# A decoder layer on one core: a new issue order on all engines, a separate semaphore for the Q and K biases, and identity transposes in the waits of both ends

## The chip, the cores and the metric

The kernel runs on one NeuronCore of one Trainium2 chip. The metric is the device time of one execution in microseconds (us). Five engines work side by side, each through its own instruction queue in the order written: TensorE (PE; its weight loads are shown apart as PEld), VectorE (DVE), ScalarE (ACT), GpSimd (POOL), and SyncE (SP), which here only issues DMAs. They meet at semaphores.

## The reference, cut to what matters

`x` is 64 batches of 256 tokens of 256 features, in float32; `ctx` is 64 batches of 77 rows of 256.

```python
# three post-norm blocks, E = 256, 16 heads of 16
a = causal_softmax((x@Wq.T+bq) @ (x@Wk.T+bk).T / 4) @ (x@Wv.T+bv)   # per head
h1 = layernorm(x  + a @ Wp.T + bp)
h2 = layernorm(h1 + softmax(h1 @ ctx.T + causal mask) @ ctx)        # 77 keys
scale = max(mean(|Wf|), 1e-5)
out = layernorm(h2 + h2 @ (scale * clip(round(Wf / scale), -1, 1)).T)
```

## The kernel before, in words

**Pairs and stages.** The 64 batches go through as 32 pairs of two (512 tokens). A pair passes three stages. The *head* transposes x (`XT`), computes Q and K (`QK`, four groups of six 512-column matmuls, since each operand is split into a high and a low part and three products are summed), splits Q and K into bfloat16 parts (`QK_HI` on ACT, `QK_REST` on DVE, `QK_MID` on ACT, `QK_COPY` and `QK_LOW` on POOL), copies these by DMA into two stacks that have a head's parts as rows (`STACK`, on SP), finds the row maxima of the scores (24 units, `MAX` on PE at L1005, a reduction on DVE at L740, two small additions on POOL, a transpose `MT` on PE at L923, a copy `MT_READ` on ACT and a DMA `MROW` that puts the maxima into the stack), and computes V (`V`, two groups of twelve matmuls). The *main* stage has 24 slots: each computes scores minus maxima (PE, L982), their exponential (ACT, L581) and a causal select (POOL, L422). Eight groups of 16 matmuls (`AV`, L912) multiply by V, four transposes (`Y`, DVE) and divisions (`DIV`, POOL) follow. The *tail* transposes the result (`YNT` on DVE, copies `YNT_HI` on ACT and `YNT_LO` on POOL), projects it (`PROJ`), normalises (`STATS` and `AGGR` on DVE, `POW` on POOL, `NORM` on ACT, L501), transposes h1 (`H1T`, L893), computes the 77-key attention (`SCORE` L872, `SCORE_MAX`, `SOFTMAX` L528, `PT` L878, `PT_READ` L533, `XAV` L885, `XAV_READ`), normalises again, transposes h2 (`H2T`, L893, with `H2T_HI` on ACT and `H2T_LO` on DVE), multiplies by the ternary weights (`FFN`, L836, and `FFN_READ` on DVE), normalises a third time and stores.

**The order of work.** In an iteration the engines work on up to four pairs: the main stage of pair p, the head of pair p+1, the tail of p-1 and the late tail of p-2. Time in an iteration is counted in 24 slots of four quarters. A table for each kind of work says at which quarter of which slot each engine issues it; 24 and more means the same place in the next iteration. The tables only order the instructions in each engine's queue: an engine that is ahead goes on, one that is behind waits. `ST` and the exponentials stand at whole slots, the `MAX` units half a slot later (`LEAD` = 9.5).

**Both ends.** Iteration -1 has a head alone. In it the weights are transposed on PE too (`first_xT`, `first_qk`), and `bias_row` makes one row of the two output biases by ten matmuls (L818, L821). That row is copied by DVE behind the first `Y` of pair 0 and then added to x. The last two iterations have the tail of pair 31 alone, next to the late tail of pair 30. PE's instructions that the waits of both ends touch are `XT`, `QK` and `MAX` of pair 0, and `H1T`, `SCORE`, `PT`, `XAV`, `H2T` and `FFN` of pair 31.

**Semaphores at the start.** SP issues the loads in this order: x of pair 0, Wq, Wk, bq, bk, Wv, Wp, Wf, the V bias in eight pieces, the output bias, the masks. PE's transposes of Wq and Wk wait for one semaphore that counts four loads:

```python
WQK_IN, W_IN = 16 * 4, 16 * 12
...
pe.wait_ge(wqk_in.sem, WQK_IN)
transpose_weights(0, w_raw[:, 0])
```

Of the kernel before, what the change touches and what calls it, by code (L numbers as in the profile page):

```python
# [12 lines left out]
P = 128  # L13
# [22 lines left out]
def decoder_layer(nc, x, ctx_in, wq, bq, wk, bk, wv, bv, wp, bp, wf, out):  # L36
    B, S, E = x.shape
    C = ctx_in.shape[1]
    NP = B // PB
# [13 lines left out]
    with ExitStack() as ctx:  # L53
# [109 lines left out]
        WQK_IN, W_IN = 16 * 4, 16 * 12  # L163
        wqk_in = Signal("wqk_in", 1, WQK_IN)
# [61 lines left out]
        def max_unit(p, t, main, head):  # L226
# [4 lines left out]
            if n < SLOTS:  # L231
# [4 lines left out]
        MT_SLOT = {21.25: 0, 27.5: 1, 33: 2, 40: 3}  # L236
        MT_READ_SLOT = {21: 0, 27: 1, 32.25: 2, 39.25: 3}
        MROW_SLOT = {20.25: 0, 28.75: 1, 29.75: 2, 33.75: 3}
        AV_SLOT = {4.25: (0, 0), 7: (0, 1), 13: (1, 0), 13.75: (1, 1), 17.25: (2, 0), 17.75: (2, 1),
                   22.25: (3, 0), 24.5: (3, 1)}  # L240
        Y_SLOT = {7.75: 0, 13.75: 1, 17.5: 2, 25.25: 3}
        DIV_SLOT = {9: 0, 17.25: 1, 18.75: 2, 24.75: 3}
        YNT_SLOT = {28.25: 0, 30.25: 1}
        YNT_HI_SLOT = {29.75: 0, 30.25: 1}
        YNT_LO_SLOT = {28.5: 0, 29.25: 1}
        STACK_SLOT = {6: (0, 0), 7.5: (0, 1), 7.75: (1, 1), 14.5: (1, 0), 19.75: (2, 1), 23: (2, 0),
                      26.75: (3, 0), 28.75: (3, 1)}
        X_SLOT = {7.5: 0}
        RES_SLOT = {1.5: 0}
        BIAS_SLOT = {3.75: 0}  # L250
        XT_SLOT = {1.75: 0, 4: 1}
        XT_HI_SLOT = {1.25: 0, 3.5: 1}
        XT_LO_SLOT = {2: 0, 4.25: 1}
        QK_SLOT = {6.5: (0, 0), 9: (0, 1), 11.75: (1, 0), 13: (1, 1)}
        QK_HI_SLOT = {6.75: (0, 0), 8.75: (0, 1), 11.25: (1, 0), 16.75: (1, 1)}
        QK_REST_SLOT = {7.25: (0, 0), 9.5: (0, 1), 10.75: (1, 0), 15.75: (1, 1)}
        QK_MID_SLOT = {7.75: (0, 0), 9.5: (0, 1), 13: (1, 0), 17: (1, 1)}
        QK_COPY_SLOT = {5.5: (0, 0), 8.5: (0, 1), 15.5: (1, 0), 18.25: (1, 1)}
        QK_LOW_SLOT = {8: (0, 0), 9.5: (0, 1), 11.75: (1, 0), 17.75: (1, 1)}
        V_SLOT = {21.25: 0, 23.5: 1}  # L260
        V_READ_SLOT = {22.75: 0, 24: 1}
        PROJ_SLOT = {8: 0, 9.5: 1}
        PROJ_READ_SLOT = {9.25: 0, 9.75: 1}
        CTXT_SLOT = {11.75: 0}
        CTXT_READ_SLOT = {11.75: 0}
        STATS_SLOT = {9.5: (0, 0), 10.5: (0, 1), 20.5: (1, 0), 21: (1, 1), 33: (2, 0), 36.5: (2, 1)}
        AGGR_SLOT = {10.5: 0, 21.5: 1, 38.75: 2}
        POW_SLOT = {11.5: 0, 22.75: 1, 39.5: 2}
        NORM_SLOT = {13: (0, 0), 13.75: (0, 1), 23.5: (1, 0), 27: (1, 1), 42.5: (2, 0), 43.5: (2, 1)}
        H1T_SLOT = {14.25: 0, 15: 1}  # L270
        H1T_READ_SLOT = {14.5: 0, 15: 1}
        SCORE_SLOT = {17: 0}
        SCORE_MAX_SLOT = {16.25: 0}
# [5 lines left out]
        XAV_READ_SLOT = {20: 0, 20.5: 1}  # L279
# [4 lines left out]
        FFN_READ_SLOT = {31: 0, 31.25: 1}  # L284
        STORE_SLOT = {40: 0, 46.5: 1}
# [17 lines left out]
        def _(sp):  # L303
# [4 lines left out]
            with nc.allow_non_contiguous_dma(reason="biases by partition"):  # L308
                for i, b in enumerate((bq, bk)):
                    sp.dma_start(bqk[:, i, :], b.rearrange("(c p) -> p c", p=P)).then_inc(wqk_in.sem, 16)  # L310
                for i, w in enumerate((wv, wp, wf)):
                    sp.dma_start(w_raw[:, 2 + i], w.rearrange("(c p) e -> p c e", p=P)).then_inc(w_in.sem, 16)
                bv_rows = bv.rearrange("(c r j d) -> r j d c", r=2, j=4, d=DH)
                for j in range(4):
                    for r in range(2):
                        at = HW * j + DH * r
                        sp.dma_start(bv_col[at:at + DH, :], bv_rows[r, j]).then_inc(w_in.sem, 16)
            sp.dma_start(bp_row[:, :], bp.rearrange("(a e) -> a e", a=1)).then_inc(w_in.sem, 16)
            sp.wait_ge(cst, CONSTANTS)
            for i, first in enumerate((KROWS + 2, KROWS)):  # L320
                sp.dma_start(stack[i][first:P, :, :].rearrange("p h (t c) -> p (h t) c", c=P),
                             mask_rows[i][first:P, :].unsqueeze(1).to_broadcast([P - first, HEADS * KT, P]))\
                    .then_inc(mask_in, 16)

# [15 lines left out]
            def iteration(p, load=False, head=False, main=False, tail=False, late=False):  # L340
                for t in STEPS:
# [9 lines left out]
                    for pair, a in heads_at(p, t, main, head):  # L351
                        if a in MROW_SLOT:
                            q = MROW_SLOT[a]
                            need_apart(sp, mT_ok, pair, q + 1)
                            sp.dma_start(stack[0][KROWS:KROWS + 2, 4 * q:4 * q + 4, :], negmax_t[:, :])\
                                .then_inc(mrow_in[q].sem, 16)
                        if a in STACK_SLOT:
                            copy_stack(*STACK_SLOT[a], pair)
# [130 lines left out]
        def _(act):  # L489
# [49 lines left out]
            def prepare(pair, a):  # L539
# [229 lines left out]
        def _(pe):  # L769
# [18 lines left out]

            def first_xT(c):

                if c == 0:
                    pe.wait_ge(wqk_in.sem, WQK_IN)
                    transpose_weights(0, w_raw[:, 0])
                    transpose_weights(1, w_raw[:, 1])

            def first_qk(n):

                if n == 2:
# [24 lines left out]
            def after_attention(pair, a):  # L823
                if a in H2T_SLOT:
                    b = H2T_SLOT[a]
                    need(pe, norm_ok[1], pair, b + 1)
                    transpose_batch(h2, b).then_inc(mm_h2T.sem, 1)
                if a in FFN_SLOT:
                    b = FFN_SLOT[a]
                    need(pe, h2T_lo_ok, pair, b + 1)  # L830
# [37 lines left out]
                if a in SCORE_SLOT:  # L868
                    need(pe, h1T_ok, pair, 2)
# [5 lines left out]
                if a in PT_SLOT:  # L875
                    need(pe, p2_ok, pair, 1)
# [3 lines left out]
                if a in XAV_SLOT:  # L880
                    b = XAV_SLOT[a]
                    need(pe, p2T_ok, pair, 1)
# [14 lines left out]
            def attend(pair, q, b):  # L897
# [18 lines left out]
                last.then_inc(mm_av.sem, 1)  # L916

            def prepare(pair, a):
# [6 lines left out]
                if a in XT_SLOT:  # L925
                    c = XT_SLOT[a]
                    if c == 0:
# [24 lines left out]
                if a in V_SLOT:  # L952
# [89 lines left out]
```

## Time and profile before

| what | us |
|---|---|
| runs: median of 3 (lowest to highest) | 1404.13 (1401.76 to 1405.38) |
| the profiled execution's own time | 1407.16 |
| its span, first to last instruction | 1405.4 |

The profile is of one execution. Busy time is what the hardware profiler records for an engine; ends of matmuls are modelled and hold their way through the array, so a group of short matmuls can look busy while PE waits briefly. Idle time before an instruction is put down to what released it. The granted clock of PE is 1.00 at 2.4 GHz and 0.50 at 1.2 GHz.

### The profile page before, as it was taken

The page shows a single profiled execution, that of the slowest core. Times are in us where ns is not written, and L with a number is a line of the kernel's source. Part 1 is how long each engine was busy: PE and PEld are TensorE (multiplying, and loading weights), DVE is VectorE, ACT ScalarE, POOL GpSimd, SP SyncE. Part 2 cuts the span into 40 slices and gives each one's busy share as a digit, 9 for nine tenths or more (in the row PEclk, how much of TensorE's full clock was granted, in tenths as well). Part 3 has the DMA queues.
Part 4 walks back from the last instruction along what each step waited for, and adds up shares of the span by engine and source line. Part 5 has one row for each costly group of instructions (what it writes and reads, how often), then busy time and mean ns, then how long its engine had stood idle before and what let it go on. Part 6 is the DMA issues. An engine that isn't in the chain of part 4 may idle for free.

```text
span 1405.4 us, 39137 instructions
## 1 busy us (share of the span) xinstructions
PE 1318.1 (94%) x13984; PEld 1053.3 (75%) x13984; DVE 1186.5 (84%) x2743; ACT 1063.6 (76%) x2182; POOL 1035.6 (74%) x1736
## 2 busy tenths in 40 slices
PE   5889999999999999999999999999999999999964
PEld 3668778777777777777777777777778777777743
DVE  4568889989888989888898988889898888889853
ACT  3467887877887787788778778878877887777653
POOL 4477778877777887777778777778877777877641
PEclk8999999999999999999999999999999999999995
DMA  6554655555565555556555555655554565555400
GB/s 142 96 99 80 125 115 104 102 114 110 97 127 110 107 101 116 99 107 126 111 107 102 116 92 115 125 107 103 110 116 92 115 121 112 98 108 99 87 21 30
DMA packets 166386, 146.27 MB, mean 104 GB/s; under 512 B 27888, under 2 KB 166193, under 8 KB 166193
## 3 DMA queue, kind: packets, MB, share of 16 engines
q1 hardware_dynamic: 166193, 143.77, 52.3%
q8 instruction: 112, 1.84, 0.5%
q14 instruction: 81, 0.66, 0.1%
HBM read 23.14 MB, written 16.78 MB: 28 GB/s over the span
## 4 chain that ended last, share of the span: by engine, by line
PE 73%; SPq 6%; DVE 5%; ACT 5%; DMA 5%; POOL 3%; issue 3%; ACTq 0%; POOLq 0%; DVEq 0%
PE ps_head L775 19%; PE ps_max L1005 10%; PE ps_av L912 10%; PE ps_st L982 9%; PE ps_tail L775 7%; SPq L337 4%; PE ps_tail L836 4%; DMA stack<-parts 3%; PE ps_tail L872 3%; PE ps_tail L885 3%; PE ps_tail L893 3%; ACT p L528 2%; PE ps_tail L878 1%; DVE y_raw L747 1%; PE ps_head L933 1%
## 5 line engine op out<-in xcount | busy, mean ns | idle before, releaser
L740 DVE TENSOR_REDUCE rowmax<-ps_max 128x2 f32<-128x512 f32 (+1 forms) x768 | 510.1, 682 | 103.7 <-PE ps_max L1005 100.8
L581 ACT ACTIVATE probs<-ps_st 128x512 f32<-128x512 f32 x768 | 440.3, 591 | 91.1 <-PE ps_st L982 89.7
L422 POOL TENSOR_SCALAR_AFFINE_SELECT probs<-probs 128x256 f32<-128x256 f32 (+1 forms) x768 | 363.0, 484 | 163.4 <-ACT probs L581 159.6
L1005 PE MATMUL ps_max<-stack 128*128 128x128 bf16 (+1 forms) x3072 | 305.9, 221 | 22.3 <-issue 9.8
L982 PE MATMUL ps_st<-stack 98*128 98x256 bf16 (+1 forms) x2048 | 297.5, 247 | 2.9 <-ACT probs L581 2.0
L1005 PEld LDWEIGHTS ps_max<-stack 128*128 128x128 bf16 (+1 forms) x3072 | 208.5, 98 | 91.1 <-issue 48.7
L912 PE MATMUL ps_av<-probs,v_ext 128*32 128x256 f32 (+1 forms) x4096 | 220.3, 333 | 5.5 <-POOL probs L422 3.9
L912 PEld LDWEIGHTS ps_av<-probs,v_ext 128*32 128x32 f32 x4096 | 107.5, 109 | 90.2 <-POOL probs L422 22.5
L449 POOL TENSOR_TENSOR parts<-rest,parts 128x512 bf16<-128x512 f32 x128 | 148.6, 1161 | 34.6 <-ACT parts L549 33.6
L982 PEld LDWEIGHTS ps_st<-stack 98*128 98x128 bf16 x2048 | 145.6, 98 | 30.4 <-issue 14.4
L443 POOL COPY parts<-parts 128x1024 bf16<-128x1024 bf16 x128 | 132.9, 1038 | 42.4 <-ACT parts L564 42.4
L501 ACT ACTIVATE h<-h,shift,rstd 128x256 f32<-128x256 f32 x256 | 135.9, 598 | 31.7 <-POOL shift L482 31.7
L549 ACT ACTIVATE parts<-rest 128x1024 bf16<-128x1024 f32 x128 | 135.7, 1060 | 30.6 <-DVE rest L720 30.6
L479 POOL TENSOR_TENSOR rstd<-vareps,neg_half 128x4 f32<-128x4 f32 (+1 forms) x99 | 99.0, 1000 | 46.8 <-DVE negmean L648 46.8
L564 ACT ACTIVATE parts<-ps_head,bqk 128x512 bf16<-128x512 f32 x128 | 87.2, 681 | 61.2 <-PE ps_head L775 60.1
L720 DVE SCALAR_TENSOR_TENSOR rest<-ps_head,bqk,parts 128x512 f32<-128x512 f32 x128 | 95.5, 746 | 32.4 <-ACT parts L564 30.6
L775 PE MATMUL ps_head<-xT_hi,wT_hi 128*128 128x512 f32 x256 | 113.6, 444 | 4.5 <-DVE rest L720 2.8
L775 PE MATMUL ps_head<-xT_lo,wT_hi 128*128 128x512 f32 x256 | 102.9, 402 | 0.0
L775 PE MATMUL ps_head<-xT_hi,wT_lo 128*128 128x512 f32 x256 | 102.8, 402 | 0.0
L457 POOL TENSOR_TENSOR y_div<-y_raw,rden 128x256 f32<-128x256 f32 x128 | 79.4, 620 | 30.3 <-DVE rden L753 30.3
L747 DVE STREAM_TRANSPOSE y_raw<-ps_av 128x512 f32<-128x512 f32 x128 | 91.1, 712 | 11.9 <-PE ps_av L912 4.1
L463 POOL TENSOR_TENSOR ynT_lo<-ynT,ynT_hi 128x512 fp32r<-128x512 f32 x64 | 82.6, 1290 | 24.0 <-ACT ynT_hi L588 24.0
(110 smaller groups left out, 2833.1 us busy)
## 6 DMA issues: line engine op xcount, KB each, us to landing
stack<-parts SPq DMA_DIRECT2D x1024, 96.0 KB, 2.8
xt<-in_x SPq DMA_DIRECT2D x32, 512.0 KB, 4.4
out<-o_sb SPq DMA_DIRECT2D x64, 256.0 KB, 2.1
ctx_sb<-in_ctx SPq DMA_DIRECT2D x32, 154.0 KB
stack<-zero_rows SPq DMA_DIRECT2D x128, 8.0 KB
stack<-negmax_t SPq DMA_DIRECT2D x128, 8.0 KB
stack<-mask_rows SPq DMA_DIRECT2D x1, 512.0 KB, 8.8
stack<-mask_rows SPq DMA_DIRECT2D x1, 480.0 KB, 6.4
```

What stands on the lines that cost most here:

```text
L422: pool.affine_select(out=part, in_=part, compare_op=ALU.is_ge, fill=0.0, base=0, pattern=[[0, n], [1, P]], channel_multiplier=-1)\
L443: pool.tensor_copy(parts[i][:, c, HI_COPIES[i], :], parts[i][:, c, HI[i]:HI[i] + 1, :].to_broadcast([P, 2, TOK]))\
L449: pool.tensor_tensor(out=parts[i][:, c, LOW[i], :], in0=rest[:, i, :], in1=parts[i][:, c, MID[i], :], op=ALU.subtract)\
L501: last = act.activation(z[:, k, :], z[:, k, :], ACT.Identity, bias=shift[:, ln, k:k + 1], scale=rstd[:, ln, k:k + 1])
L549: act.activation(parts[i][:, c, MIDS[i], :], rest[:, i:i + 1, :].to_broadcast([P, 2, TOK]), ACT.Copy).then_inc(mid_ok.sem, 1)
L581: act.activation(probs[:, q % 2, s % 6, :], ps_st[s % 2][:, :], ACT.Exp, scale=SCALE).then_inc(exp_ok.sem, 1)
L740: dve.tensor_reduce(out, ps_max[n % 2][:, :].rearrange("p (j c) -> p j c", c=cols), axis=AX.X, op=ALU.max, negate=True).then_inc(max_ok.se ...
L747: dve.transpose(y_raw[:, q % 2].rearrange("p k r -> p (k r)"), ps_av[:, :])\
L775: last = pe.matmul(dst, a(c), m(c), start=(n == 0), stop=(n == 3 * chunks - 1))
L912: last = pe.matmul(ps_av[HW * j:HW * j + HW, b * S + kb * P:b * S + S], v_ext[:, T * b + kb, 4 * q + j, :], pr, start=(kb == 0), stop=(kb ...
L982: last = pe.matmul(ps_st[s % 2][:, at:at + queries.stop - queries.start], stack[1][0:KROWS + 2, h, keys], stack[0][0:KROWS + 2, h, queries ...
L1005: last = pe.matmul(ps_max[n % 2][:, P * j:P * j + P], stack[0][0:depth, h, queries], stack[1][0:depth, h, keys], start=True, stop=True)
```

## The change

Four things are changed. (1) Nearly all entries of the order tables are new; the kinds of work and their count are the same. (2) The loads of bq and bk count on a semaphore `bqk_in` of their own, and ACT waits for it ahead of the first `QK_HI` of pair 0. (3) `bias_row` moves from behind the second `V` of pair 0 to behind the second `AV` of pair 0. (4) `fill(n)` issues n transposes of the identity into a bank of PSUM that is free there, with no semaphore, ahead of waits of pair 0 and pair 31. The first `MROW` of pair 0 is also issued by name ahead of `STACK` (2, 1).

```diff
-        WQK_IN, W_IN = 16 * 4, 16 * 12
-        wqk_in = Signal("wqk_in", 1, WQK_IN)
+        WQK_IN, BQK_IN, W_IN = 16 * 2, 16 * 2, 16 * 12
+        wqk_in, bqk_in = Signal("wqk_in", 1, WQK_IN), Signal("bqk_in", 1, BQK_IN)
...
-        MT_SLOT = {21.25: 0, 27.5: 1, 33: 2, 40: 3}
+        MT_SLOT = {21.5: 0, 27.5: 1, 33.75: 2, 38.25: 3}
...
-        AV_SLOT = {4.25: (0, 0), 7: (0, 1), 13: (1, 0), 13.75: (1, 1), 17.25: (2, 0), 17.75: (2, 1),
-                   22.25: (3, 0), 24.5: (3, 1)}
+        AV_SLOT = {4.5: (0, 0), 7.75: (0, 1), 13: (1, 0), 13.25: (1, 1), 18.75: (2, 0), 19.5: (2, 1),
+                   22.75: (3, 0), 24.25: (3, 1)}
...
-        YNT_SLOT = {28.25: 0, 30.25: 1}
-        YNT_HI_SLOT = {29.75: 0, 30.25: 1}
+        YNT_SLOT = {20.75: 0, 26: 1}
+        YNT_HI_SLOT = {22.25: 0, 29.25: 1}
...
-        XT_SLOT = {1.75: 0, 4: 1}
+        XT_SLOT = {4.25: 0, 5.5: 1}
...
-        QK_SLOT = {6.5: (0, 0), 9: (0, 1), 11.75: (1, 0), 13: (1, 1)}
+        QK_SLOT = {8.25: (0, 0), 10: (0, 1), 11.25: (1, 0), 14: (1, 1)}
...
-        V_SLOT = {21.25: 0, 23.5: 1}
-        V_READ_SLOT = {22.75: 0, 24: 1}
+        V_SLOT = {23.25: 0, 25.5: 1}
+        V_READ_SLOT = {23.75: 0, 26.25: 1}
...
-        NORM_SLOT = {13: (0, 0), 13.75: (0, 1), 23.5: (1, 0), 27: (1, 1), 42.5: (2, 0), 43.5: (2, 1)}
+        NORM_SLOT = {13: (0, 0), 13.5: (0, 1), 25: (1, 0), 25.25: (1, 1), 45.5: (2, 0), 47.5: (2, 1)}
...
-        SOFTMAX_SLOT = {17.25: 0}
-        PT_SLOT = {18: 0}
-        PT_READ_SLOT = {18.25: 0}
+        SOFTMAX_SLOT = {17.5: 0}
+        PT_SLOT = {19.75: 0}
+        PT_READ_SLOT = {19.75: 0}
...
-        XAV_SLOT = {20.25: 0, 20.75: 1}
+        XAV_SLOT = {21: 0, 21.5: 1}
...
-        H2T_SLOT = {24.75: 0, 28.75: 1}
-        H2T_HI_SLOT = {24: 0, 29.25: 1}
-        H2T_LO_SLOT = {25.75: 0, 29.75: 1}
-        FFN_SLOT = {29.75: 0, 30.5: 1}
+        H2T_SLOT = {27: 0, 27.25: 1}
+        H2T_HI_SLOT = {26.5: 0, 28.5: 1}
+        H2T_LO_SLOT = {28.25: 0, 28.5: 1}
+        FFN_SLOT = {28.5: 0, 29.5: 1}
...
+                    if pair == 0 and (c, i) == (0, 0):
+                        act.wait_ge(bqk_in.sem, BQK_IN)
...
+            def fill(n):
+
+                for _ in range(n):
+                    pe.transpose(ps_max[0][:, 0:P], ident[:, :], ident[:, :])
...
                 if a in H2T_SLOT:
                     b = H2T_SLOT[a]
+                    if pair == NP - 1:
+                        fill(16 if b == 0 else 6)
                     need(pe, norm_ok[1], pair, b + 1)
...
                 if a in FFN_SLOT:
                     b = FFN_SLOT[a]
+                    if pair == NP - 1:
+                        fill(3)
                     need(pe, h2T_lo_ok, pair, b + 1)
...
                 if a in H1T_SLOT:
                     b = H1T_SLOT[a]
+                    if pair == NP - 1:
+                        fill(10 if b == 0 else 3)
...
                 if a in PT_SLOT:
+                    if pair == NP - 1:
+                        fill(8)
                     need(pe, p2_ok, pair, 1)
...
                 last.then_inc(mm_av.sem, 1)
+                if pair == 0 and (q, b) == (0, 1):
+                    bias_row()
...
                     c = XT_SLOT[a]
+                    if pair == 0 and c == 0:
+                        fill(7)
...
                     last.then_inc(mm_v.sem, 1)
-                    if pair == 0 and b == 1:
-                        bias_row()
...
                         if pair == 0 and n == 0:
+                            fill(10)
                             pe.wait_ge(mask_in, 32)
```

Further turns stand behind the second `XT` of pair 0 (5) and behind its first `QK` (6), and three each ahead of `SCORE` and of both `XAV` of pair 31.

## Rows read from the trace of the kernel before

**Rows 1.** The page: span, busy time by engine, granted clock in 40 slices

```profile
span 1405.4 us, 39137 instructions
...
PE 1318.1 (94%) x13984; PEld 1053.3 (75%) x13984; DVE 1186.5 (84%) x2743; ACT 1063.6 (76%) x2182; POOL 1035.6 (74%) x1736
...
PEclk8999999999999999999999999999999999999995
```

**Rows 2.** Stretches: length, busy PE, PEld, DVE, ACT, POOL, clock, DMA share, GB/s

```profile
90.00:1330.00 1240.00, 1209.16 (x13108) 971.21 (x13109) 1102.14 (x2544) 990.01 (x2039) 965.53 (x1596) 1.00 0.55 108
...
45.00:90.00 45.00, 37.75 (x418) 27.15 (x417) 28.00 (x47) 27.45 (x51) 27.89 (x51) 0.96 0.54 98
```

**Rows 3.** The line of the exponentials: ns least/median/most, first and last start

```profile
L581 ACT ACTIVATE probs<-ps_st x768: 569/592/645, 46.1 to 1353.2; 128x512 f32<-128x512 f32 x192
```

**Rows 4.** PEld's waits from 120 to 1320 us: us in all, times, longest

```profile
PEld ps_max L1005 <- issue: 43.2, 157, 1.2
PEld ps_av L912 <- POOL probs L422: 16.9, 85, 0.2
PEld ps_tail L878 <- ACT p L528: 15.4, 29, 0.5
PEld ps_av L923 <- POOL negmax L438: 14.0, 40, 0.5
PEld ps_max L1005 <- DMA stack<-parts: 12.6, 23, 1.6
```

**Rows 5.** The line of the loads of Wq and Wk

```profile
L307 SPq DMA_DIRECT2D w_raw<-in_L_attn_Wk x1: 469/469/469, 1.8 to 1.8; - x1
...
DMA to landing us min/median/max: 4.2/4.2/4.3
```

**Rows 6.** The chain from 0 to 50 us: start, us, what

```profile
2.87 5.86 DMA bqk<-in_L_attn_bk
...
13.11 2.91 PE ps_head L775 x6
...
41.92 1.50 PE ps_head L775 x12
43.42 1.73 PE ps_tail L818 x8
45.14 0.62 PE ps_tail L821 x2
```

**Rows 7.** The chain from 0 to 120 us: a later QK group

```profile
63.88 1.67 PE ps_head L775 x6
```

**Rows 8.** The chain from 1350 us to the end

```profile
1357.79 0.60 ACT h2T_hi L537
1358.39 0.98 ACT h L501 x2
...
1359.42 1.13 PE ps_tail L893 x4
...
1361.80 0.71 DVE ynT L758
...
1372.51 1.06 PE ps_tail L893 x4
...
1374.24 3.71 PE ps_tail L872 x16
...
1394.44 2.92 PE ps_tail L836 x16
```

**Rows 9.** The chain from 1325 us to the end, tail of pair 30

```profile
1342.41 2.02 PE ps_tail L872 x16
...
1347.01 0.68 PE ps_tail L878 x4
```

**Rows 10.** Two stretches with the granted clock (columns as in rows 2)

```profile
74.00:78.00 4.00, 2.24 (x13) 2.05 (x14) 1.48 (x3) 1.37 (x4) 3.35 (x8) 0.69 0.61 102
...
1374.00:1378.00 4.00, 3.69 (x16) 3.48 (x16) 0.03 (x1) 0.19 (x1) 0.00 (x0) 0.50 0.00 0
```

More of the change, by code:

```diff
@@ new lines, in decoder_layer @@
+        STACK_SLOT = {13.25: (0, 0), 17: (0, 1), 17.25: (1, 1), 19.5: (1, 0), 20: (2, 0), 20.75: (2, 1),
+                      21.75: (3, 0), 31: (3, 1)}
+        X_SLOT = {14: 0}
+        RES_SLOT = {6: 0}
+        BIAS_SLOT = {3.5: 0}
+        XT_SLOT = {4.25: 0, 5.5: 1}
+        XT_HI_SLOT = {3.5: 0, 5.25: 1}
+        XT_LO_SLOT = {4.5: 0, 5.5: 1}
+        QK_SLOT = {8.25: (0, 0), 10: (0, 1), 11.25: (1, 0), 14: (1, 1)}
+        QK_HI_SLOT = {8.5: (0, 0), 10.5: (0, 1), 11.5: (1, 0), 14: (1, 1)}
@@ new lines, in decoder_layer @@
+        QK_REST_SLOT = {7.75: (0, 0), 10.25: (0, 1), 12.25: (1, 0), 15.5: (1, 1)}
+        QK_MID_SLOT = {9.5: (0, 0), 10.75: (0, 1), 15.5: (1, 0), 20: (1, 1)}
+        QK_COPY_SLOT = {9: (0, 0), 10: (0, 1), 15: (1, 0), 20.25: (1, 1)}
+        QK_LOW_SLOT = {9.75: (0, 0), 10: (0, 1), 17: (1, 0), 20.75: (1, 1)}
+        V_SLOT = {23.25: 0, 25.5: 1}
+        V_READ_SLOT = {23.75: 0, 26.25: 1}
+        PROJ_SLOT = {9.25: 0, 10.25: 1}
+        PROJ_READ_SLOT = {9.25: 0, 10.25: 1}
+        CTXT_SLOT = {10.75: 0}
@@ new lines, in decoder_layer @@
+        CTXT_READ_SLOT = {10.75: 0}
+        STATS_SLOT = {10: (0, 0), 10.75: (0, 1), 22: (1, 0), 22.25: (1, 1), 32.75: (2, 0), 35.25: (2, 1)}
+        AGGR_SLOT = {10.75: 0, 22.25: 1, 38.25: 2}
+        POW_SLOT = {11.25: 0, 23.75: 1, 40.5: 2}
+        NORM_SLOT = {13: (0, 0), 13.5: (0, 1), 25: (1, 0), 25.25: (1, 1), 45.5: (2, 0), 47.5: (2, 1)}
+        H1T_SLOT = {14: 0, 14.25: 1}
+        H1T_READ_SLOT = {14.25: 0, 14.75: 1}
+        SCORE_SLOT = {16.75: 0}
+        SCORE_MAX_SLOT = {16.75: 0}
@@ L309, in _ @@
                 for i, b in enumerate((bq, bk)):
-                    sp.dma_start(bqk[:, i, :], b.rearrange("(c p) -> p c", p=P)).then_inc(wqk_in.sem, 16)
+                    sp.dma_start(bqk[:, i, :], b.rearrange("(c p) -> p c", p=P)).then_inc(bqk_in.sem, 16)
                 for i, w in enumerate((wv, wp, wf)):
@@ L323, in _, with row_of_maxima @@
                     .then_inc(mask_in, 16)
+            def row_of_maxima(q, pair):
+                need_apart(sp, mT_ok, pair, q + 1)
+                sp.dma_start(stack[0][KROWS:KROWS + 2, 4 * q:4 * q + 4, :], negmax_t[:, :])\
+                    .then_inc(mrow_in[q].sem, 16)
             def copy_stack(q, i, pair):
@@ L351, in iteration @@
                     for pair, a in heads_at(p, t, main, head):
[L352 to L356, printed above, removed]
+                        if a in MROW_SLOT and not (pair == 0 and MROW_SLOT[a] == 0):
+                            row_of_maxima(MROW_SLOT[a], pair)
                         if a in STACK_SLOT:
+                            if pair == 0 and STACK_SLOT[a] == (2, 1):
+                                row_of_maxima(0, 0)
                             copy_stack(*STACK_SLOT[a], pair)
@@ L794, in first_xT @@
                     transpose_weights(1, w_raw[:, 1])
+                else:
+                    fill(5)
             def first_qk(n):
-                if n == 2:
+                if n == 1:
+                    fill(6)
+                elif n == 2:
                     pe.wait_ge(vcst, 4)
@@ L868, in after_attention @@
                 if a in SCORE_SLOT:
+                    if pair == NP - 1:
+                        fill(3)
                     need(pe, h1T_ok, pair, 2)
@@ L875, in after_attention @@
                 if a in PT_SLOT:
+                    if pair == NP - 1:
+                        fill(8)
                     need(pe, p2_ok, pair, 1)
@@ L881, in after_attention @@
                     b = XAV_SLOT[a]
+                    if pair == NP - 1:
+                        fill(3)
                     need(pe, p2T_ok, pair, 1)
```

39 lines of the change are left out of this document (8 added, 31 removed).

## The prediction

> **What bounds the kernel now.** I read the page first, then the stretches, then PE's waits, then the chain at both ends. The page shows PE busy for 94% of 1405.4 us, DVE 84%, ACT and POOL about three quarters [rows 1]. The stretches show where the rest lies: from 90 to 1330 us PE is busy 1209 of 1240 us at a granted clock of 1.00, while from 45 to 90 us it idles 45.00 - 37.75 = 7.25 us [rows 2]. So there are three parts. The exponentials start at 46.1 us and the last one at 1353.2 us, 768 of them [rows 3], so one iteration of 24 takes (1353.2 - 46.1) / 767 x 24 = 40.9 us; ahead of that lies a start of 46 us, behind it an end of 1405.4 - 1353.2 = 52 us.
>
> In the middle PE looks saturated, but the weight loads show what the modelled ends hide. Between 120 and 1320 us (1200 / 40.9 = 29.3 iterations) they waited 16.9 us for the select, 15.4 for the softmax, 14.0 for the split maxima and 12.6 for the stacks' DMAs [rows 4]: 46.3 us, or 1.58 an iteration, for three producers that a better order could put earlier, and 0.43 for DMAs. The 43.2 us put down to "issue" name nothing that an order moves; I count no gain there. The middle can thus gain about 2 us of 40.9 an iteration at most, and lose without such a limit. Both ends are chains of single instructions, where each microsecond taken off the chain counts.
>
> **The change, part by part: the start.** The transposes of Wq and Wk wait for bk, whose DMA ran 2.87 + 5.86 = 8.73 us [rows 6]. Wk was issued at 1.8 and needs 4.2 to 4.3 us to land, so it is in at 6.1 us [rows 5]. With the biases on their own semaphore the transposes start 8.7 - 6.1 = 2.6 us sooner. The new wait on ACT costs nothing: it stands ahead of the first `QK_HI`, behind a QK group that began at 13.11 and even 2.6 us sooner and at the upper clock ends past 12, when bk has been in for 3 us [rows 6]. Bounds 2.0 to 2.6; I take -2.6.
>
> The first QK group takes 2.91 us for six matmuls [rows 6], a later one 1.67 [rows 7]: the lower clock level costs 1.24 us a group. Two groups run so there. The turns of the identity ahead of them (7, 5 and 6) give PE work from about 3 us on. If the clock has risen by then, they save up to 2.5 us; if not, nothing. I take -1.2.
>
> The ten turns ahead of the first `MAX` unit can stand on the chain. Four transposes take 1.06 us at the lower level [rows 8] and 0.68 at the upper [rows 9], drain included, so ten cost 1.7 to 2.7 us, or nothing if `MAX` would wait for the stack's DMA anyway. I take +1.2, because the drain is paid once.
>
> The second V group (1.50 us) and `bias_row` (1.73 + 0.62) lie on the chain ahead of the first score slot [rows 6]; both leave it, 3.85 us. They come back in iteration 0, where PE idles 7.25 us in 45 [rows 2], so between nothing and all of it returns. There is a new wait too: DVE's copy of the bias row stands right behind the first `Y`, and `bias_row` now starts only when that `Y` may start, so DVE waits up to 2.35 - 0.7 = 1.6 us, with reductions and the `QK_REST` of pair 1 queued behind. Bounds -3.85 to +1.6; I take -2.0. Putting the first `MROW` ahead of `STACK` (2, 1) by name changes nothing: the new table has it there anyway, with nothing of SP's between. The start sums to -2.6 - 1.2 + 1.2 - 2.0 = -4.6 us (-9 to +2).
>
> **The end.** In the last tail, `YNT` of the second half starts at 1361.80, because DVE first does `H2T_LO` of pair 30, which comes late: ACT copies the first half (0.60), then normalises the second (0.98), then PE transposes it (1.13) [rows 8]. The new order has both halves normalised together and both transposed together, and on DVE `YNT` stands ahead of `H2T_LO`. From the first transpose's end at 1357.8 the path is the second transpose (1.13), its copy (about 0.60) and `YNT_HI` (a copy of the same size): 1360.1 instead of 1361.80 + 0.71 + 0.60 = 1363.1. I take -3.0 (0 to -4).
>
> At the end the clock is at the lower level: 0.50 from 1374 to 1378 us [rows 10]. Seven PE groups of the chain lie in that stretch, the first of 1.06 us at 1372.51, the last of 2.92 at 1394.44, in all 14.9 us; the sixteen `SCORE` matmuls take 3.71 there [rows 8] and 2.02 for pair 30 [rows 9], a ratio of 0.54. At the upper level the seven would take 8.1 us, 6.8 less; I count at most 6.2, since DVE paces the second `XAV`. The turns fill only part of each wait, so I take half, -3.1 (0 to -6.2). What they could delay (three turns ahead of the second `XAV` and `FFN`, at most 0.8 us each) is hidden by DVE's 0.9 us reads of the first halves; without that cover +1.5. The end sums to -6.1 us (-10 to +1.5).
>
> **The middle.** `PT` goes from 0.75 slots behind `SOFTMAX` to 2.25: that can end its wait, 15.4 / 29.3 = 0.53 us an iteration. The third quad's two `AV` groups go 1.5 and 1.75 slots later against the same select: part of 0.58. `MT` of the second quad keeps its place, but V and both `H2T` now stand between it and its last `MAX` unit: 0.48 [rows 4]. Against this stand three tighter places. `XAV` follows `PT` by 1.25 slots instead of 2.25, and the way there is `PT` 0.68 [rows 9], a copy of about 0.60 [rows 8] and an exponential of 0.59 [rows 3], 1.9 us against 1.25 x 1.70 = 2.1: from 0 to 1.2 us, I take 0.35. The second `FFN` follows a packed row on ACT: two normalisations (0.98 each), three exponentials, four copies and a short one, 2.0 + 1.8 + 2.4 + 0.3 = 6.5 us, then `H2T_LO` of about 0.7, while PE has V, two `H2T`, two `XT`, one `AV`, one `FFN` and nine short groups to issue, about 7 us by the same rows: from 0 to 1.3 us, I take 0.6. The second quad's second `AV` stands half a slot nearer to its select, and `AV` of the fourth a quarter: 0.3. Sum -1.58 + 0.35 + 0.6 + 0.3 = -0.33; as an estimate -0.3 us an iteration, over 30 full ones -9 us. SP's DMAs keep their order around the stacks; I count nothing for them, and up to 0.43 either way.
>
> **The sum.** -4.6 - 6.1 - 9 = -19.7 us. From the profiled execution's 1407.16 us (its span and 1.8 us around it) that is 1387.5; the runs' median, 1404.13, lies 3.0 us lower, so I forecast 1404.1 - 19.7 = 1384.4 us.
>
> **A rule against the turns.** Between 74 and 78 us the clock was 0.69, though PE had been at work before and was busy 2.24 of 4 us [rows 10]: partly filled waits do not always keep it up. The Trainium skill ("TensorE: Matmul & The Clock Gate", "A second HAM failure mode: psum-queue depth-cycling") says that short idle times between groups of matmuls are enough to make the clock swing between its levels. By that rule the turns would give back nothing; this stretch agrees, and only the run can show it for the ends.
>
> **The rivals.**
> 1. The clock stays low in both ends, the rest as above: 1384.4 + 1.2 + 3.1 = 1388.7. For it speaks the stretch from 74 us; against it that the turns take the longest waits.
> 2. The new order is worth nothing in the middle, the ends as summed: 1404.1 - 10.7 = 1393.4. For it: the relief of 1.58 is met by new waits that I could only bound.
> 3. The middle gains most of the three waits, 1.2 to 1.6 us an iteration, and no new wait comes: 1404.1 - 10.7 - 36 to 48 = 1345 to 1357; half as much would be 1370. For it: nothing else holds PE there. Against it: the tighter places.
> 4. The other side: the second `FFN` waits for ACT's packed row in every iteration, 1.3 us, and PE's other waits move instead of ending, by 0.5 us less: 30 x 0.8 = 24, so 1404.1 - 10.7 + 24 = 1417. It decides from 0.5 us an iteration on, where it eats both ends' gain and 0.3%.
> 5. The change does not do what it says: moved work returns in full, the turns cost what they give, the middle stays, and only the biases' 2.6 us are left: 1401.5.
>
> **How the numbers follow.** Forecast 0.33, rivals 0.20, 0.20, 0.10, 0.13, 0.04. Faster by over 0.3% (4.2 us, about what this kernel's runs can tell from no change) means under 1399.9: the forecast and rivals 1 to 3, less 0.04 for their upper bounds: 0.79. Rival 5 and that 0.04 lie within 0.3%: 0.08. Slower: 0.13. Leaving out rival 4 and the far half of rival 3 leaves 1362 to 1406; the likeliest case alone would be 1376 to 1393.
>
> **What would show it.** In the changed profile the transposes of Wq should start near 6.2 us, the first exponential near 39 to 42, and the iteration should be near 40.6 us. PEld's waits for the softmax and the split maxima should be nearly gone, with a wait of the second `FFN` (L836) for DVE's `H2T_LO`, or of `XAV` for its copy, in their place. At the end `YNT_HI` should end near 7 us behind the start of the last exponential instead of 10, and `SCORE` take nearer 2.0 than 3.7 us. An iteration above 41.4 us makes the prediction wrong whatever the ends do; one under 40 makes the forecast's middle wrong.

## The result, and the profile after

The changed kernel takes 1357.76 us in the median of 4 runs (1356.17 to 1359.47), the kernel before 1402.95 beside it: a ratio of 0.967 (95% interval 0.9645 to 0.9694), 45 us or 3.3% faster. The forecast was 1384.4, its range 1362 to 1406: the sign was right, the size was not. The profiled execution of after took 1358.16 us with a span of 1356.3, so the two spans differ by 1405.4 - 1356.3 = 49.1 us. The profiled execution of before lies 4.2 us above the median of its runs (1407.16 against 1402.95), so the traces differ by some 4 us more than the medians.

The page of after, for [rows 1]:

```profile
span 1356.3 us, 39309 instructions
...
PE 1295.0 (95%) x14070; PEld 1054.0 (78%) x14070; DVE 1182.7 (87%) x2743; ACT 1061.0 (78%) x2182; POOL 1035.0 (76%) x1736
...
PEclk9999999999999999999999999999999999999989
```

The line of the exponentials in after, for [rows 3]:

```profile
L587 ACT ACTIVATE probs<-ps_st x768: 568/590/610, 37.4 to 1311.1; 128x512 f32<-128x512 f32 x192
```

Two stretches of after (columns as in [rows 2]):

```profile
45.00:90.00 45.00, 37.48 (x389) 26.46 (x386) 27.23 (x46) 24.93 (x45) 29.68 (x51) 0.92 0.50 93
...
1321.00:1352.00 31.00, 19.38 (x149) 17.07 (x148) 17.08 (x63) 11.62 (x28) 6.09 (x13) 0.99 0.05 17
```

The exponentials split the 49.1 us. The first one starts 8.7 us sooner (46.1 to 37.4), the first iteration takes 3.5 us more (37.24 to 40.74), all later exponentials together 36.9 us less, and from the last one's start to the end it is 7.0 us less (52.2 to 45.2). So the start gave 5.2 (forecast 4.6), the end 7.0 (forecast 6.1) and the middle 36.9 (forecast 9): a mean iteration went from 40.90 to 39.85 us, and the last pair's own 23 exponentials, without heads beside them, from 36.98 to 32.82. The mean over all exponentials has both in it; over the thirty full iterations alone it is 41.10 and 40.00.

PEld's waits in after, from 120 to 1290 us (us in all, times, longest), for [rows 4]:

```profile
PEld ps_max L1035 <- issue: 39.7, 115, 1.4
PEld ps_max L1035 <- DVE rowmax L746: 17.1, 58, 0.4
...
PEld ps_av L939 <- POOL probs L426: 6.4, 30, 0.2
PEld ps_tail L912 <- ACT p2T L537: 5.9, 21, 0.3
...
PEld ps_st L1011 <- ACT probs L587: 5.6, 28, 0.2
PEld ps_max L1035 <- DMA stack<-parts: 2.5, 8, 0.6
...
PEld ps_tail L855 <- DVE h2T_lo L661: 0.2, 1, 0.2
```

Three rows of before, from the same window, that [rows 4] does not have:

```profile
PEld ps_max L1005 <- DVE rowmax L740: 6.9, 35, 0.2
...
PEld ps_head L775 <- DVE rest L720: 5.6, 28, 0.3
PEld ps_head L775 <- ACT v_ext L570: 4.7, 29, 0.2
```

The softmax and the split maxima are gone from the list, the select keeps 6.4 of some 17 us [rows 4], and `QK`'s and V's waits, which I had not counted, are gone too. All but one of the select's waits left stand at the second quad's first `AV`, whose slot is the same in both tables. New are `XAV` behind its copy (5.9) and `ST` behind an exponential (5.6); the reductions hold PE for 10 us more; the second `FFN` waits 0.2 us in all.

### The profile page after: what moved, and what is told of

Same layout as the page of the kernel before. It is cut to its first block, busy times and chain, and to the rows that moved or that the text cites. A ratio compares the mean times of both kernels' runs of the same rounds, so it can differ in the third digit from the quotient of the medians.

```text
span 1356.3 us, 39309 instructions
## 1 busy us (share of the span) xinstructions
PE 1295.0 (95%) x14070; PEld 1054.0 (78%) x14070; DVE 1182.7 (87%) x2743; ACT 1061.0 (78%) x2182; POOL 1035.0 (76%) x1736
## 3 DMA queue, kind: packets, MB, share of 16 engines
q8 instruction: 112, 1.84, 0.5%
## 4 chain that ended last, share of the span: by engine, by line
PE 85%; DVE 4%; SPq 3%; DMA 3%; issue 2%; ACT 2%; POOL 1%; ACTq 0%; POOLq 0%; DVEq 0%
PE ps_head L781 20%; PE ps_av L939 13%; PE ps_max L1035 13%; PE ps_st L1011 11%; PE ps_tail L781 6%; PE ps_tail L855 5%; PE ps_tail L912 5%; PE ps_tail L920 4%; PE ps_tail L895 3%; DMA stack<-parts 3%; SPq L342 2%; PE ps_head L964 2%; DVE rowmax L746 2%; PE ps_tail L903 1%; DVE bnst L704 1%
## 5 line engine op out<-in xcount | busy, mean ns | idle before, releaser
L746 DVE TENSOR_REDUCE rowmax<-ps_max 128x2 f32<-128x512 f32 (+1 forms) x768 | 504.7, 678 | 61.0 <-PE ps_max L1035 59.4
L1035 PEld LDWEIGHTS ps_max<-stack 128*128 128x128 bf16 (+1 forms) x3072 | 210.6, 98 | 92.1 <-issue 46.1
L939 PE MATMUL ps_av<-probs,v_ext 128*32 128x256 f32 (+1 forms) x4096 | 214.2, 333 | 3.6 <-POOL probs L426 2.6
L704 DVE BATCH_NORM_STATS2 bnst<-h 128x6 f32<-128x256 f32 x256 | 92.6, 416 | 0.1
```

The lines of the kernel that those rows point to most:

```text
L704: last = dve.bn_stats(bnst[:, ln, k, :], ln_tiles[ln][:, k, :])
L746: dve.tensor_reduce(out, ps_max[n % 2][:, :].rearrange("p (j c) -> p j c", c=cols), axis=AX.X, op=ALU.max, negate=True).then_inc(max_ok.se ...
L939: last = pe.matmul(ps_av[HW * j:HW * j + HW, b * S + kb * P:b * S + S], v_ext[:, T * b + kb, 4 * q + j, :], pr, start=(kb == 0), stop=(kb ...
L1035: last = pe.matmul(ps_max[n % 2][:, P * j:P * j + P], stack[0][0:depth, h, queries], stack[1][0:depth, h, keys], start=True, stop=True)
```

## The experiments

Each kernel ran beside the kernel before on the same chip; medians of 4 runs or more, ratios to before with 95% intervals. The runs of after stand in another session than those of the experiments, and the median of before moved by up to 3 us between sessions; differences to after are good to about that. "Gap" is the time from the start of the PE instruction ahead to the start of the one named, less the spacing that such instructions have within a group, as a mean over 22 iterations.

**The order and the ends, each alone.** `e1` has the new tables with the old start and end; `e2` the old tables with the biases apart, the bias row later and the turns.

> The new tables alone: no turns of the identity, the biases on the old semaphore, the bias row behind the second V. Theory A (the middle carries the change: 1.2 us an iteration, about 37 us of the 45): ratio to before 0.970 to 0.974, iteration near 39.9 us, first exponential near 43 us. Theory B (the clock that the turns keep up, and the shorter start, carry a good part): ratio 0.98 or higher, with an iteration above 40.3 us.

> The old tables with the other three edits: biases apart, bias row behind the second AV of pair 0, turns in the waits. Theory A: 7 to 12 us less than before (2.6 from the biases, up to 2.5 from the clock at the start, up to 6 from the clock at the end), ratio 0.991 to 0.995, the iteration unchanged at 40.9 us. Theory B: 20 us or more, ratio 0.986 or lower.

`e1`: 1369.54 us, 0.9751 (0.9723 to 0.9779). `e2`: 1408.93 us, 1.0033 (1.0012 to 1.0053). The order alone carries 35 of the 45 us: in its trace an iteration takes 40.11 us and the end 50.7, and the first exponential, which theory A had near 43 us, is already at 38.82:

```profile
L581 ACT ACTIVATE probs<-ps_st x768: 567/590/607, 38.8 to 1320.6; 128x512 f32<-128x512 f32 x192
```

The ends alone bring less than in after (first exponential at 39.86 instead of 46.13, the end 49.7 instead of 52.2), and the middle takes it back, which neither theory had: iteration 0, where the bias row now stands, is 4.1 us longer, the thirty full ones 0.38 us each. In a trace of `e2` PE waits longer for the copies of the stacks (23.7 us instead of 11.0). SP's queue shows one such place:

```profile
362.59 0.38 SPq L367 DMA_DIRECT2D out<-o_sb  x1
363.08 3.52 SPq L342 DMA_DIRECT2D stack<-parts  x4
366.65 0.69 SPq L327 DMA_DIRECT2D stack<-negmax_t  x1
...
368.95 2.60 SPq L342 DMA_DIRECT2D stack<-parts  x4
```

Four copies take 2.6 us to issue and here 3.5, and what stands behind them on SP is issued later by as much. From 100 to 1300 us, 58 of `e2`'s issues take over 0.9 us instead of 0.60, in before 30. The section on the hardware comes back to them. The two parts do not add up: 35 us faster and 4 us slower alone, 45 us faster together.

**The relieved waits, put back one at a time** into the kernel after: `e3` has `PT` 1.5 slots earlier, `e4` the third quad's `AV` 1.5 and 1.75 slots earlier, `e15` the second V group 1.5 slots earlier.

```diff
-        PT_SLOT = {19.75: 0}
+        PT_SLOT = {18.25: 0}                                          (e3)
-        ... 18.75: (2, 0), 19.5: (2, 1), ...
+        ... 17.25: (2, 0), 17.75: (2, 1), ...                         (e4, AV_SLOT)
-        V_SLOT = {23.25: 0, 25.5: 1};  V_READ_SLOT = {23.75: 0, 26.25: 1}
+        V_SLOT = {23.25: 0, 24: 1};    V_READ_SLOT = {23.75: 0, 24.5: 1}   (e15)
```

> The changed kernel with PT put back to 0.75 slots behind SOFTMAX (slot 18.25 instead of 19.75). Theory S (each relieved wait counts by itself, at the size of its row of before): the wait of PT for the softmax comes back at about 0.5 us an iteration, the iteration goes from 39.85 to 40.3 or 40.4 us and the time up by 14 to 17 us. Theory J (the gain is that of the whole order; one wait taken back is made good by slack elsewhere): the wait comes back, but the time goes up by less than 6 us.

> The changed kernel with both AV groups of the third quad put back to slots 17.25 and 17.75. Theory S: their waits for the select come back, 0.2 to 0.35 us an iteration, 6 to 10 us in all. Theory J: under 3 us, or over 15 us because DVE's and ACT's work behind these groups was placed for the later slots.

> The kernel after with the second V group and its copy 1.5 slots earlier, ahead of the second quad's last MAX units instead of behind them, so that it no longer fills the time from the last maximum over DVE and GpSimd to MT of that quad. Theory S (each wait is worth its own row): the gap of 0.37 us that the kernel before had at MT comes back, or part of it, because both H2T still stand there: 0 to 0.37 us an iteration, 1358 to 1369 us. Theory J (what is late in the new order is later than it was): a wait of over 0.5 us an iteration, 1373 us and more, as it was for the softmax and the select.

`e3`: 1442.63 us, 1.026 (1.0221 to 1.0299), 85 us over after. `e4`: 1382.19, 0.984 (0.981 to 0.987), 24 over. `e15`: 1417.1, 1.0103 (1.0085 to 1.0121), 59 over. All cost more than the rows that I had read for them in before. `e3`'s wait of PEld:

```profile
PEld ps_tail L903 <- ACT p L532: 59.4, 27, 2.2
```

In before `PT` waited 0.5 us for the softmax [rows 4]; in the new order 2.2, in every iteration: the softmax ends 32.4 us into an iteration where it ended at 31.3, and PE comes to `PT` earlier. Theory S, a wait is worth its row, was wrong by a factor of five; J was right for `e4` and `e15` (gaps of 0.66 at the second `AV`; 0.39 at V, 0.92 at the third quad's first `MAX` and 0.54 at `H2T`, none of them at `MT`), and wrong for `e3`. The granted clock also fell in `e3`: 0.98 from 90 to 1290 us, where after has 1.00.

**The same moves alone in the old order.** `e5` puts `PT` 1.25 slots later in the kernel before, `e6` the second V group where after has it, and the transposes of the next x near their place there, both behind the second quad's last `MAX` unit.

```diff
-        PT_SLOT = {18: 0};     PT_READ_SLOT = {18.25: 0}
+        PT_SLOT = {19.25: 0};  PT_READ_SLOT = {19.75: 0}                (e5)
-        V_SLOT = {21.25: 0, 23.5: 1}; XT_SLOT = {1.75: 0, 4: 1}
+        V_SLOT = {21.25: 0, 25.5: 1}; XT_SLOT = {3.75: 0, 5: 1}         (e6, with their copies)
```

> The kernel before, with the transpose of the probabilities (PT) alone 1.25 slots later on PE and its copy 1.5 slots later on ACT. PE's queue is in order, and PT's weight load waits there for the softmax: 0.42 us in every iteration by PE's own gaps. Theory S (each wait is worth its own row): the gap goes and nothing else moves, 0.42 x 30 = 13 us faster than before, so about 1392 us (1389 to 1396), and the other gaps keep their sizes. Theory J (waits of one queue hang together): PE arrives earlier at the next late producers, whose gaps grow by what PT gives up, above all at the copies of the stacks and the split maxima: less than 6 us, 1399 to 1406 us.

> The kernel before, with the second V group and the transposes of the next x moved to where they stand between the second quad's last MAX unit and its MT, as in the kernel after. They are to cover the chain from the last maximum over DVE and GpSimd to MT: gaps of 0.37 us at MT of the second quad and 0.15 at the first MAX unit of the third, in every iteration. Theory S: both go, 0.5 x 30 = 15 us faster, about 1390 us (1387 to 1394). Theory J: less than 6 us, 1399 to 1406 us, with the gap found again at the landing of a stack or at the next pair's first MAX unit.

`e5`: 1510.8 us, 1.0772 (1.0725 to 1.0819). `e6`: 1457.8 us, 1.0372 (1.0355 to 1.0389). Both theories were wrong: the moves cost 105 and 52 us. In `e5` the wait for the softmax goes and a larger one comes one step behind it:

```profile
PEld ps_tail L885 <- ACT p2T L533: 64.0, 26, 2.5
```

The copy, later on ACT, now stands behind other work there, and `XAV`, which was not moved, waits 2.5 us. In this trace, whose execution took 1524.58 us, PE's clock is 0.95 from 90 to 1290 us, and an iteration takes 44.7 us. In `e6` `AV` waits for the select instead (47.1 us in all) and the transposes of x wait 0.69 us.

**PE's last large gap.** In after it stands ahead of the next pair's first `MAX` unit: 0.49 us (0.01 to 1.16), until four copies have landed that SP issues right behind the load of x: the unit starts 0.08 to 0.13 us behind the last landing in all of 28 iterations. `e7` and `e9` move that load in SP's queue, `e13` also gives x a fourth buffer.

```diff
-        X_SLOT = {14: 0}
+        X_SLOT = {17.5: 0}     (e7)      {11.5: 0}     (e9)      {8: 0}, XBUF = 4     (e13)
```

> The kernel after, with the load of x (512 KB) 3.5 slots later, behind the copies of the first stacks instead of between them. What is left of PE's waits in the kernel after is largest ahead of the next pair's first MAX unit, 0.49 us an iteration on average (0.01 to 1.16), and it ends when the four copies issued right behind the x load have landed. If the x load makes them late, by its place in SP's queue (0.6 us) or by its bytes, the gap falls under 0.2 and the kernel is 8 to 15 us faster than after: 1343 to 1350 us. If the copies are late because GpSimd's low halves are (in most iterations their issue starts within 0.1 us of the second low half's end), nothing changes: 1355 to 1360 us. The x load may also be late for its own transposes in its new place; then the first XT would wait and the time would be above 1360 us.

> The kernel after, with the load of x (512 KB) 2.5 slots earlier, ahead of the third row of maxima, in a stretch where SP only waits for that row. If the x load's 0.6 us of issue or its bytes make the next four copies of stack (0, 1) land late, PE's gap ahead of the next pair's first MAX unit (0.49 us an iteration in after) falls under 0.25 and, because nothing takes the x load's old place in front of a row of maxima, the iteration goes from 39.85 to 39.4 to 39.6 us and the whole to 1343 to 1352 us. If GpSimd's low halves set the landing, the gap stays near 0.5 and the time within 1355 to 1360 us. The start should lose 0.6 us of SP's issue in either case.

> The kernel after with a fourth buffer for x, and the load of x 6 slots earlier, in the stretch of some 5 us in which SP only waits for the third row of maxima. With the fourth buffer the load waits for nothing there. If the load (0.6 us of issue, 512 KB) is what makes the four copies of stack (0, 1) land late, PE's gap of 0.49 us ahead of the first MAX unit falls under 0.15 and nothing takes its place: the iteration goes from 39.85 to about 39.4 us and the whole to 1340 to 1348 us. If GpSimd's second low half sets the landing (its end is within 0.1 us of the issue of those copies in most iterations), the gap stays over 0.35 and the time is 1353 to 1360 us.

`e7`: 1379.91 us, 0.9812 (0.9795 to 0.9828). `e9`: 1450.31, 1.0333 (1.0316 to 1.035). `e13`: 1346.12 (1342.77 to 1349.77), 0.9591 (0.9569 to 0.9612). In `e7` the gap is gone and the fourth row of maxima, now behind the load, comes late; in `e9` SP stands up to 10 us in front of the load, whose buffer is not yet free, and the third row of maxima comes late by up to 3.0. PEld's wait in `e7`, then SP's and PEld's in `e9`:

```profile
PEld ps_st L1011 <- DMA stack<-negmax_t: 28.2, 28, 1.2
```

```profile
SPq L349 <- DVE h L676: 257.1, 27, 10.0
...
PEld ps_st L1011 <- DMA stack<-negmax_t: 73.1, 27, 3.0
```

Neither delay was in the expectations. `e13` takes away both: the gap is under 0.1 us, an iteration 39.42 us, and its `issue` row falls from 39.7 to 25.2 us. So 14 us of what the profile put down to "issue" was a wait for these copies. The load's place in SP's queue and its bytes were moved together, so how much is due to either is not shown:

```profile
PEld ps_max L1035 <- issue: 25.2, 97, 0.5
```

`e13` beats both kernels, by 12 us the one after. Its end is the weak part: in the profiled run the clock is at its lower level for 17 us from 1315 us on. That run and one other have a mean clock of 0.983 and take 1348 and 1350 us, the other two 0.992 and 1343 and 1344 us.

**The turns.** `e8` is after without any turn, `e11` with the start's alone, `e12` with the end's alone, `e14` is `e13` without the three turns ahead of the second `XAV` and the second `FFN`; `e10` is after with 64 satisfied waits ahead of SP's loop.

```diff
             def fill(n):
-                for _ in range(n):
+                for _ in range(0):                        (e8; e12: 0 for the four of the start)
...
-                    if pair == NP - 1:
+                    if pair == NP:                        (e11, all six of the end)
...
+                    if pair == NP - 1 and b == 0:         (e14: XAV and FFN)
...
+            for _ in range(64):
+                sp.wait_ge(cst, CONSTANTS)                (e10)
```

> The kernel after, with no turn of the identity anywhere; all else as there. If the turns are what keeps PE's clock at the upper level in the last waits, the stretch from the last exponential to the end goes back from 45.2 us to 50 to 51 us with a granted clock near 0.50 in it, and the first exponential comes 0 to 2 us later: 1363 to 1367 us in all. If the shorter waits of the new order keep the clock up by themselves, the end stays within 1 us of 45.2 and, as three turns that stood on the chain twice (0.33 us each) are gone, the time is 1355 to 1359 us. The middle should not change: an iteration of 39.9 us.

> The kernel after with the turns of the identity at the start alone (28 of them), none at the end. If the two sets work for themselves, the first exponential is at 37.4 us and the iteration 39.85 us as in after, and the end takes the 50.5 us that it takes with no turn anywhere: 1357.8 + 5.3 = 1363 us (1361 to 1366). The kernel without any turn had an iteration of 40.14 us: if that is a matter of the start's turns, this one has 39.85; if it comes from the last ones or from how the code of PE and the others happens to lie, it has 40.1 and the time is 1369 to 1374 us.

> The kernel after with the turns of the identity at the end alone, none at the start. If the two sets work for themselves, the first exponential is at 38.2 us, the iteration 40.1 us as in the kernel without any turn, and the end 45.2 us as in after: 1372.1 - 5.3 = 1367 us (1364 to 1369). If the slower middle came from the missing last turns, the iteration is 39.85 us and the time 1357 to 1361 us. Together with the kernel that has only the start's turns this says what each set is worth.

> As the kernel with the fourth buffer for x, but without the three turns of the identity ahead of the second XAV and without those ahead of the second FFN of the last pair, which stood on the chain of the kernel after for 0.33 us each. If the turns before them keep the clock up, the end is 0.5 to 0.7 us shorter (44.6 us). If these six are needed for the clock, it falls in the last 10 us and the end is 1 to 3 us longer than 45.2.

> The kernel after, with 64 waits on SP that are satisfied already, ahead of its loop: no work, but every later instruction of SP lies further back in its code. They cost SP some 0.06 us each at the start, up to 4 us, so the verdict is by the length of an iteration (39.85 us in after) and by where SP's long issues fall (39 of the issues between 100 and 1300 us take over 0.9 us instead of 0.60, always beside a packet of instruction loading, and in after they stand at the 50th, 51st, 57th and 0th of the 88 issues of two iterations). If SP's own code loading holds them, they move to other places of the 88 and the iteration may change by 0.1 to 0.5 us either way. If they come from something that does not depend on SP's code (the loading of another engine's code, the DMA queue itself), they stay where they are and the iteration is 39.8 to 39.9 us.

| kernel | us | first exponential | iteration | end |
|---|---|---|---|---|
| after | 1357.76 | 37.4 | 39.85 | 45.2 |
| `e8` no turns | 1372.11 | 38.2 | 40.14 | 50.5 |
| `e11` start's alone | 1362.41 | 36.5 | 39.84 | 49.9 |
| `e12` end's alone | 1360.68 | 37.0 | 39.93 | 45.2 |
| `e14` | 1348.24 | 38.0 | 39.48 | 49.2 |
| `e10` | 1359.75 | 36.6 | 39.86 | 45.5 |

The end's turns are worth 5 us where they hold the clock. The stretch of `e11` that answers to after's 0.99:

```profile
1318.00:1350.00 32.00, 19.73 (x91) 16.10 (x91) 14.07 (x50) 11.10 (x26) 5.32 (x11) 0.61 0.05 17
```

They do not hold it in every kernel. Of the ten traces with the new tables and the end's turns (`e14` with six fewer), six have an end of 45.2 to 45.9 us; in the four others (`e4`, `e7`, `e13`, `e14`) the clock falls to its lower level for 17 us and the end takes 49.2 to 50.3, as without turns. What decides it is open.

The start's turns bring nothing to the first exponential (36.0 to 38.4 us over after and the kernels made from it here, in no order by turns): what sets it in after is SP's queue, below. Nor do they decide PE's first groups alone. With them the first two `QK` groups take 1.63 to 1.90 us each; without them 2.90 and 2.90 in before and `e8`, 2.90 and 1.64 in `e1`, but 1.64 twice in `e5`, `e6` and `e12`.

`e8` came out over its expectation and `e12` under. From the first to the last exponential both kernels without any turn, `e8` and `e1`, take 8 to 9 us more than after. In each, 4 to 5 us of it is one long iteration (44.35 and 45.16 us) with a fall of the clock at 305 and 789 us, right behind a wait of 1.8 and 1.9 us at the next pair's first `MAX`; all four runs of `e8` lie above its expectation (1368.95 to 1374.73), so it is not the chance of one, and the rest is open. `e14` is within the scatter of `e13`: its end is 49.2 us, not the 44.6 or the 46 to 48 expected, and the last six turns are not to be told from nothing.

## Why the prediction was right and wrong

**The step that failed** is the middle's sum, "-1.58 + 0.35 + 0.6 + 0.3 = -0.33" us an iteration. Measured: 40.90 - 39.85 = -1.05, over the thirty full iterations 41.10 - 40.00 = -1.10. By the rows of both traces (120 to 1290 us, 28.6 iterations of before and 29.4 of after), the three waits lost 1.58 - 6.4 / 29.4 = 1.36 [rows 4], near what I had taken. The terms set against them did not come: `XAV` 0.20 instead of 0.35, the second `FFN` 0.01 instead of 0.6, the second quad's second `AV` and the fourth's nothing instead of 0.3. For `FFN` I added whole instructions on both sides, 7.2 us on ACT and DVE against 7 on PE; in the trace it is 4.09 against 4.44 us from the second transpose, and `H2T_LO` ends 0.30 to 0.42 us ahead of `FFN` in all of 22 iterations. What I had left at nothing moved both ways: DMA landings -0.34 ([rows 4] against 2.5 / 29.4), `QK` and V -0.36 (10.3 / 28.6), against reductions +0.34 and `ST` +0.19. Rows and iteration agree in size, not to the last tenth: a weight load's wait is partly hidden by the matmul before it (`PT` in before: 0.5 us on PEld, a gap of 0.42 on PE). That the last pair gained 4.2 us more was in no term. That "issue" names nothing an order moves was wrong as well, though it mattered little to the forecast: in after the row is 0.1 us an iteration smaller, and `e13` takes 14 us more off it.

This is rival 3, at 0.10, whose "1.2 to 1.6 an iteration" and 1345 to 1357 us lie next to the result. Rival 4 falls with the 0.2 us of `FFN`. Rivals 2 and 5 fall with `e1`, whose middle is 25 us shorter than before's.

**The start** was right in sum (-5.2 for -4.6), and that is luck. `e1` has 4.9 of the 5.2 (its first exponential and first iteration together take 78.5 us, before 83.4, after 78.2) with the biases on the old semaphore and without a turn: its second V group, at slot 25.5, leaves the start by the table, and `bias_row` with it. And before's profiled execution started late. `e5`, whose edit touches nothing ahead of the first exponential, has its first exponential at 41.9 us:

```profile
L581 ACT ACTIVATE probs<-ps_st x768: 570/592/641, 41.9 to 1469.2; 128x512 f32<-128x512 f32 x192
```

The transposes of Wq start at 6.43 us (forecast 6.2), -2.3 against before; but bk landed at 8.73 us in before and at 7.16, 7.34 and 7.87 in `e5`, `e1` and `e6`, which load alike, so with Wk in at 6.4 us the term is worth 0.8 to 2.3. The chain of after (start, us, what):

```profile
6.43 1.53 PE ps_tail L791 x8
...
9.90 1.65 PE ps_head L781 x6
...
26.88 1.52 SPq L342
28.45 0.60 SPq L342
29.09 2.71 DMA stack<-parts
31.85 0.62 PE ps_max L1035 x4
...
46.04 1.93 PE ps_tail L833 x8
47.97 0.62 PE ps_tail L836 x2
```

A QK group takes 1.65 us instead of 2.91 [rows 6], as it does in some kernels without turns, and that is not worth 1.2: from 16.95 to 29.1 us the chain runs through SP, which issues one copy after the other at 0.6 us, one of them at 1.52. For the same reason the ten turns ahead of `MAX` cost nothing, where I took 1.2. `bias_row` stands on the chain again at 46 us, and iteration 0 is 3.5 us longer: of the 3.85 us moved nearly all came back (2.4 in `e1`).

**The end** was right in sum (-7.0 for -6.1), and the two terms were off in opposite directions. `YNT_HI` ends 7.4 us behind the last exponential's start (forecast 7, before 9.9), yet the projection that reads it begins 10.1 us behind (before 11.4), because the second-last pair's `FFN` stands ahead of it, 3.80 us at the lower clock: `e1`, which has this and no turns, gained 1.5, not 3.0. The turns gave 5 instead of 3.1, in a kernel where they held the clock. The chain of after from there on:

```profile
1317.78 3.80 PE ps_tail L855 x16
...
1330.62 2.02 PE ps_tail L895 x16
...
1337.70 0.33 PE ps_max L798 x3
1338.03 0.88 PE ps_tail L912 x4
...
1346.94 0.33 PE ps_max L798 x3
1347.27 0.94 PE ps_tail L855 x8
```

`SCORE` takes 2.02 us instead of 3.71 [rows 8]. The three turns ahead of the second `XAV` and `FFN` do stand on the chain, 0.33 us each, where I called them hidden: 0.7 us.

**Rival 1**, that the clock stays low in both ends, is refuted for the end: 0.99 from 1321 to 1352 us with turns, 0.61 without (`e11`). The rule of the Trainium skill that I weighed ("TensorE: Matmul & The Clock Gate", "A second HAM failure mode: psum-queue depth-cycling") leaves room for this: idle times let the clock swing, and here filling part of each was enough in after; `e4`, `e7` and `e13`, with the same turns, still fell for 17 us in their profiles. For the start the rival was not decided, since the first groups were short without turns too.

## What to carry to other kernels

A small wait of an in-order queue, read in one order, does not price the place of that instruction in another. Steps of 1.5 and 1.75 slots were worth 24 to 85 us in the new order, and two of these moves made alone in the old one, towards their new places, cost 52 and 105: move an instruction together with its copy and its consumers on the other engines, or leave it. For a new wait, take the distance between the producer's end and the consumer's start from rows of instructions that really stand in a row, not sums of everything between. And when a wait is named "issue" in every iteration, look at DMAs that land just before its end: here an earlier load with a fourth buffer, which costs memory, gave 12 us. And before a profiled difference at the start is put down to a change, look at a second trace of the same start: two here are 4 us apart.

## What the runs showed of the hardware

SP's issues are not all alike. Between 100 and 1300 us, in nine of the kernels together (before, after, `e1`, `e2`, `e8` to `e12`), 358 of them took over 0.9 us (up to 2.3) instead of 0.60, and beside 357 of these, from 1.0 us before to 0.3 us behind, the records of the DMA queues hold a packet of instruction loading; beside ordinary ones (under 0.7 us) it is 2257 of 11137, 20%. They recur at fixed places of the 88 issues of two iterations: about the 50th, 57th and 0th in the kernels of the new order that have the start's turns (`e9` lacks the 57th), the 38th, 51st, 64th and 77th in `e1`, `e8` and `e12`, which lack them. SP's own code does not set the place: `e10` has it 32 instructions further back (its 64 waits are 32 in the trace), and the places stay. What the two groups differ in is PE's code, 28 turns longer ahead of the loop. The instruction packets come on two queues, here in after (packets, MB, share):

```profile
q8 instruction: 112, 1.84, 0.5%
q14 instruction: 81, 0.66, 0.1%
```

The bytes fit PE's 28140 matmuls and weight loads on q8 and the other 11169 instructions on q14, with 65 and 59 bytes for each by these numbers, an estimate. A packet of q8 stands beside 355 of the 358 long issues, one of q14 beside 60; beside ordinary issues it is 11% for either queue. So the long issues go with the loading of one queue, by its size PE's, and not with the other. That this loading is what holds SP's issues is the reading that fits, and it would explain part of `e2`'s slower middle; it was not tried by itself, and only 355 of the 927 packets of q8 in that time stand beside a long issue. The Trainium skill ("Runtime: NRT & Kernel Launch", "Instruction fetch mechanics") says that each engine's code is refilled in blocks of 16 KiB over its own queue and that this is mostly hidden. The trace agrees on the size for q8 (1.84 MB in 112 packets), not for q14 (0.66 MB in 81), and it has two such queues, not one for each engine. The 39 long issues of after take together 24 us more than 0.60 each; how much of that PE sees is not shown.

The longest waits cost more than themselves. With a wait of 2.2 us in each iteration (`e3`) PE's clock is at its lower level for 51 us in all between 80 and 1300 us, with one of 2.5 us (`e5`) for 130 us, where before, whose longest wait is 1.6 us [rows 4], shows no fall. In between it is mixed: the falls of `e8` and `e1` follow waits of 1.8 and 1.9 us, and other waits as long in the same traces have none behind them.
